# A post-norm decoder layer on one core: heads outermost with later layers behind, against batches outermost with later layers in between

**Trace summary.** One profiled execution on the slowest core, in us unless ns is written; L12 is line 12 of the kernel. 1 busy time (PEld: TensorE's weight loads), 2 busy tenths in 40 slices (PEclk: granted clock), 3 DMA queues, 4 the chain that ended last, 5 costly groups with the idle time before them and its releaser, 6 DMA issues. The chain is left out here.

```text
span 515.2 us, 9081 instructions
## 1 busy us (share of the span) xinstructions
PE 418.8 (81%) x2737; PEld 374.1 (73%) x2737; DVE 384.8 (75%) x720; ACT 242.1 (47%) x579; POOL 270.6 (53%) x326
## 2 busy tenths in 40 slices
PE   3498999899898998998989976996882543977884
PEld 2388989798787987988879866996772433766763
DVE  2493887978978879788787773447788988677586
ACT  2223757666557666566566563442403351165121
POOL 3381665746756567566574464687235040068243
PEclk9989999999999999999999998999877565889898
DMA  7635452331322513213200006200003000000010
GB/s 229 145 144 136 89 79 47 83 68 48 66 66 71 52 42 81 75 41 69 60 0 0 1 2 163 75 1 2 0 28 137 0 0 1 0 2 0 1 51 31
DMA packets 37383, 28.15 MB, mean 55 GB/s; under 512 B 6624, under 2 KB 36776, under 8 KB 36776
## 3 DMA queue, kind: packets, MB, share of 16 engines
q1 hardware_dynamic: 34736, 26.14, 20.3%
q0 software_dynamic: 2624, 1.72, 1.9%
HBM read 24.62 MB, written 3.22 MB: 54 GB/s over the span
## 5 line engine op out<-in xcount | busy, mean ns | idle before, releaser
L326 POOL TENSOR_SCALAR prob<-prob,rinv 128x256 f32<-128x256 f32 x128 | 67.8, 606 | 71.8 <-DVE rinv L659 71.8
L520 ACT ACTIVATE qk_hi<-proj,bias 128x512 fp32r<-128x512 f32 x64 | 44.0, 688 | 59.1 <-PE proj L399 58.9
L651 DVE SCALAR_TENSOR_TENSOR qk_lo<-proj,bias,qk_hi 128x512 fp32r<-128x512 f32 x64 | 47.8, 747 | 26.1 <-ACT qk_hi L520 25.4
L540 ACT ACTIVATE prob<-score,negmax 128x256 f32<-128x256 f32 x128 | 60.0, 480 | 0.1
L296 POOL TENSOR_TENSOR code<-code,scal 128x512 f32<-128x512 f32 x32 | 50.0, 1562 | 12.3 <-DMA scal<-in_L_attn_wk_scales 12.3
L397 PE MATMUL proj<-xt_hi,wqk_hi 128*128 128x512 f32 x128 | 52.2, 408 | 1.0 <-DVE qk_lo L651 1.0
L442 PE MATMUL ptp<-ident,prob 128*128 128x128 f32 x256 | 39.4, 276 | 15.2 <-POOL prob L326 15.2
L399 PE MATMUL proj<-xt_hi,wqk_lo 128*128 128x512 f32 x128 | 51.7, 404 | 0.0
L398 PE MATMUL proj<-xt_lo,wqk_hi 128*128 128x512 f32 x128 | 51.7, 404 | 0.0
L442 PEld LDWEIGHTS ptp<-ident,prob 128*128 128x128 f32 x256 | 30.0, 141 | 28.5 <-POOL prob L326 17.6
L641 DVE TENSOR_SCALAR negmax<-rowmax 128x2 f32<-128x2 f32 x64 | 48.6, 759 | 2.2
(11 more groups left out here) (242 smaller groups left out, 1349.5 us busy)
## 6 DMA issues: line engine op xcount, KB each, us to landing
table<-ot SPq DMA_DIRECT2D x1, 2052.0 KB, 6.7
code<-in_L_attn_wq_codes SPq DMA_DIRECT2D x16, 128.0 KB, 2.2
scal<-in_L_attn_wq_scales SPq DMA_DIRECT2D x64, 32.0 KB, 3.0
code<-in_L_attn_wk_codes SPq DMA_DIRECT2D x16, 128.0 KB, 3.4
scal<-in_L_attn_wk_scales SPq DMA_DIRECT2D x64, 32.0 KB, 3.8
code<-in_L_attn_wv_codes SPq DMA_DIRECT2D x8, 256.0 KB, 3.5
scal<-in_L_attn_wv_scales SPq DMA_DIRECT2D x32, 64.0 KB, 3.5
code<-in_L_attn_wo_codes SPq DMA_DIRECT2D x8, 256.0 KB, 2.6
```

The source lines that it names most:

```text
L326: pool.tensor_scalar(prob[k][:, q, :], prob[k][:, q, :], rinv[k][:, q:q + 1], 1.0, ALU.mult, ALU.mult).then_inc(prob_ready, 1)
L520: act.activation(qk_hi[par][:, m, half * 512:(half + 1) * 512], proj[QK_SLOT[t] % 2][:, :], ACT.Identity, bias=bias[:, bass.ds(m * HEADS + ...
L540: last = act.activation(prob[k][:, q, :], score[k][:, q, :], ACT.Exp, bias=negmax[k][:, q:q + 1], scale=SCALE, accum_out=rowsum[k][:, q:q ...
L651: dve.scalar_tensor_tensor(qk_lo[par][:, m, cols], proj[QK_SLOT[t] % 2][:, :], bias[:, bass.ds(m * HEADS + head, 1)], qk_hi[par][:, m, col ...
```

**Starting point.**

| What | Value |
|---|---|
| measured time | 520.02 us |
| span of the profiled execution | 515.2 us |
| TensorE busy | 418.8 us (81%), 2737 matmuls |
| VectorE busy | 384.8 us (75%) |
| ScalarE busy | 242.1 us (47%) |
| GpSimd busy | 270.6 us (53%) |
| VectorE, one low part of q or k (512 columns) | 747 ns, 64 times |
| VectorE, maxima of the scores, then their negation | 679 ns and 759 ns, 64 times each |
| VectorE, low part of the turned probabilities | 670 ns, 64 times |
| VectorE, low part of v | 691 ns, 32 times |
| VectorE, attention output with bias to SBUF | 473 ns, 64 times |

**Computes.**

```python
q, k, v = (mx(x, W) + b for W, b in qkv)          # 256 -> 16 heads x 128
a = softmax(q @ k.T / sqrt(128)) @ v              # per batch and head
x = _ln(x + mx(a, wo) + bo)                       # 2048 -> 256
# quantised expert, weights given per batch (256x256 and 256x128), SmoothQuant to int8:
#   s = sqrt(colmax|x| / colmax|w|); x/s and w*s rounded to 127 levels of their row maxima
gate, up = split(sq_linear(x, gate_up[b]))
x = _ln(x + sq_linear(silu(gate) * up, down[b]))
# top-2 of 8 experts: each expert is W plus a sparse delta scattered at mask_idx
top, at = top_k(clip(x @ gate_w.T), 2); rw = softmax(top)
vals = sum_k rw_k * (softmax(expert_atom_weights) @ atoms * sigmoid(importance))[at_k]
x = _ln(x + x @ W.T + segment_sum(x[:, cols] * vals, rows))
```

**Patch.** The kernel becomes one program, fully unrolled: 64 steps, one head of one batch each, every step cut into six slots. Batches 0 and 1 share the eight weight pairs in turn; batches 2 and 3 follow, each through eight pairs, with the five newest pairs kept in a ring of five and the others made again (14 loads for 8). q and k are projected for one head of one batch (256 rows). The out-projection of a head follows in the next step and adds to a PSUM bank that was begun with x plus bias. The later layers of a batch are cut into about 70 slots and placed by tables (`X1_AT`, `CHAIN_AT`) between the attention steps; those of the last batch come after the last step. q's weights and bias carry the softmax scale, so that the maxima are negated as they are made. Each of the attention's PSUM tensors has one bank. Sigmoid is made with Tanh where it was made with Exp, and the smoothing scales are applied along partitions before the rows are turned. The other engines' queues follow the same slots. The core of the diff:

```diff
-        def passes(eng, body, setup):
-            for t in range(3, STEPS):
-                body(-1, t)
-                setup(t)
-            for t in range(STEPS):
-                body(0, t)
-            with eng.Fori(1, PAIRS - 1) as i:
-                for t in range(STEPS):
-                    body(i, t)
-            for t in range(STEPS):
-                body(PAIRS - 1, t)
...
+RING = 5
+STAGES = 3
+UNITS = B * PAIRS
+STEPS = 2 * UNITS
+LOADS = PAIRS + 2 * (PAIRS - RING)
...
+PER = 6
+X1_AT = [181, 193, 289, 385]
+CHAIN_AT = [190, 248, 306, 389]
...
+FFN = 49
+STATS3, RSTD3, NORM3, STORE = 67, 68, 70, 71
...
+        qk_ps, v_ps = ps("qk_ps", [P, 2, S]), ps("v_ps", [P, TB, 256])
+        score, ptp = ps("score", [P, TB, S]), ps("ptp", [P, TB, S])
+        o_ps = ps("o_ps", [P, 512])
+        out_ps = [ps(f"out_ps{k}", [P, TB, D]) for k in range(2)]
+        link = ps("link", [P, 512])
...
+            def project_out(n):
+                u, par = n // 2, n % 2
+                l, b = load_of(u), batch_of(u)
+                bank = out_ps[b % 2]
+                if n == FIRST_STEP[b]:
...
+                    pe.matmul(flat(bank), ident[:, :], flat(xb[b % 2]), start=True, stop=False)
+                pe.wait_ge(o_low, n + 1)
...
+                for j in range(TB):
+                    rows = slice(j * P, (j + 1) * P)
+                    last = three(bank[:, j, :], o_hi[:, rows], o_lo[:, rows], hi[:, 3, par, :], lo[:, 3, par, :],
+                                 False, n == LAST_STEP[b] and j == TB - 1)
...
+            for n in range(FIRST, STEPS + 1):
+                if 0 <= n < STEPS:
+                    turn_probs(n)
+                tail(PER * n)
+                if 0 <= n - 1:
+                    project_out(n - 1)
+                tail(PER * n + 1)
+                if n + 3 < STEPS:
+                    project_qk(n + 3, 0)
+                tail(PER * n + 2)
+                if n + 3 < STEPS:
+                    project_qk(n + 3, 1)
+                tail(PER * n + 3)
+                if 0 <= n < STEPS:
+                    weigh(n)
+                tail(PER * n + 4)
+                if 0 <= n + 2 < STEPS:
...
+                    scores(n + 2)
+                tail(PER * n + 5)
+                if 0 <= n + 2 < STEPS:
+                    project_v((n + 2) // 2, n % 2)
+            for s in range(PER * (STEPS + 1), END):
+                tail(s)
...
+            def chunk(g, f):
+                j, c = f // CHUNKS, f % CHUNKS
...
+                if f and g < B - 1:
+                    pe.wait_ge(f_scaled, FS * g + f)
...
+            def maxima(n):
+                dve.wait_ge(score_made, n + 1)
+                dve.tensor_reduce(negmax[n % 2][:, :], score[:, :, :], AX.X, ALU.max, negate=True).then_inc(max_made, 1)
```

More of the change, by code:

```diff
@@ L68, in attention, with program @@
+WT_AT = [100, 108]
+SCATTER_AT = 39
+RAW_AT = 138
+WALL_AT = 145
+def program(nc, a, out):
+    table = nc.dram_tensor("table", (TABLE_ROWS, EXPERTS), F32, kind="Internal").ap()
+    x = a["x"]
+    codes = [a[f"L0_attn_w{m}_codes"] for m in "qkvo"]
+    scales = [a[f"L0_attn_w{m}_scales"] for m in "qkvo"]
+    bias_rows = [a[f"L0_attn_b{m}"] for m in "qkv"]
+    guw, dw = a["fside_BxS2xS2_0"], a["ctx_1024"]
     with ExitStack() as ctx:
@@ L197, in value_unit @@
[L197 to L201, removed]
+        ident, ones = sb("ident", [P, P]), sb("ones", [P, P])
+        ident_16 = sb("ident_16", [P, P], BF16)
+        w_hi_sb = [sb(f"w_hi{k}", [P, 4, KT, 256], F32R) for k in range(RING)]
+        w_lo_sb = [sb(f"w_lo{k}", [P, 4, KT, 256], F32R) for k in range(RING)]
+        code = [sb(f"code{k}", [P, 512]) for k in range(STAGES)]
@@ new lines, in program, with tenant @@
+        weight, second = sb("weight", [P, TB, EXPERTS]), sb("second", [P, TB, EXPERTS])
+        slab = sb("slab", [P, 2 * KT * (WIDE + D + EXPERTS) + 4096])
+        slab_at = nc.sbuf_base - 4 * (2 * KT * (WIDE + D + EXPERTS) + 4096)
+        places = [slab_at, slab_at]
+        def tenant(which, name, shape, dt=F32):
+            size = 2 if dt is BF16 else 4
+            for n in shape[1:]:
+                size *= n
+            places[which] += -(-size // 32) * 32
+            return nc.alloc_sbuf_tensor_at(name, shape, dt, offset=places[which] - -(-size // 32) * 32)
@@ new lines, in scatter @@
+            def scatter(t):
+                if t == 0:
+                    pool.wait_ge(zeroed, 16)
+                    pool.wait_ge(summed_made, 1)
+                    pool.wait_ge(place_made, 1)
+                else:
+                    pool.wait_ge(scattered, 16 * t)
+                pool.indirect_dma_start(
+                    out=table, out_offset=bass.IndirectOffsetOnAxis(ap=place[:, t:t + 1], axis=0),
+                    in_=summed[:, t * EXPERTS:(t + 1) * EXPERTS], in_offset=None,
+                    compute_op=ALU.add).then_inc(scattered, 16)
@@ new lines, in power, with balance @@
+            def power(tiles=range(TB)):
+                cols = slice(tiles[0], tiles[-1] + 1)
+                pool.wait_ge(var_made, powers[0] + 1)
+                powers[0] += 1
+                then(pool.tensor_scalar(base[:, cols], mv[:, cols, 1], EPS_LN, None, ALU.add))
+                pool.tensor_tensor(rstd[:, cols], base[:, cols], half_power[:, cols], ALU.pow).then_inc(rstd_made, 1)
+            powers = [0]
+            def balance(g, second):
+                n = 1 if second else KT
+                pool.wait_ge(base_made, 2 * g + second + 1)
+                then(pool.tensor_tensor(root[:, 0:n], amax[:, 2:2 + n], half_power[:, 4:4 + n], ALU.pow))
+                pool.tensor_scalar(smooth[:, 0:n], root[:, 0:n], EPS_Q, None, ALU.max).then_inc(smooth_made, 1)
@@ new lines, in tail @@
+            def tail(s):
+                for t in range(NS_TILES):
+                    if s == SCATTER_AT + PER * t:
+                        scatter(t)
+                for m in range(CHUNKS * KT):
+                    if s == WALL_AT + 4 * m + 2:
+                        wall_lower(m)
+                if s == XT2_AT + 4:
+                    add_bias(2)
+                if s == CHAIN_AT[0] + XT_NEXT + 4:
+                    add_bias(3)
+                for g in range(B):
+                    t = s - CHAIN_AT[g]
+                    if s == X1_AT[g] + RSTD:
+                        power()
+                    if t == SMOOTH:
+                        balance(g, 0)
+                    if t == SW:
+                        smooth_weights(g, 0)
+                    if t == SMOOTH2:
+                        balance(g, 1)
+                    if t == SDW:
+                        smooth_weights(g, 1)
+                    if t == RSTD2:
+                        power()
+                    for f in range(FS):
+                        if t == FFN + 2 * f + 2:
+                            add_chunk(g, f)
+                    if g < B - 1 and t == RSTD3:
+                        power()
+                    if g == B - 1 and t in (RSTD3, RSTD3 + 2):
+                        power([(t - RSTD3) // 2])
@@ L1046, in project @@
-            def project(first, last_unit):
-                for u in range(first, last_unit):
-                    heads, rows = unit_of(u)
-                    pe.wait_ge(o_lo_dve if low_by_dve(u) else o_lo_pool, low_count(u))
-                    b, j = u // UPB, u % UPB * TB // UPB
-                    for k, h in enumerate(range(heads.start, heads.stop)):
-                        last = three(banks[b // NB][:, b % NB, j * D:(j + 1) * D], o_hi[u % RING][:, k, :],
-                                     o_lo[u % RING][:, k, :], wo_hi[:, h, :], wo_lo[:, h, :], h, HEADS)
-                    last.then_inc(o_used, 1)
@@ new lines, in project_v @@
+            def project_v(u, j):
+                l, b = load_of(u), batch_of(u)
+                if j == 0:
+                    if FIRST_UNIT[l] == u:
+                        wait_low(pe, 4 * l + 2)
+                    if u:
+                        pe.wait_ge(v_low, u)
+                hi, lo = w_hi_sb[l % RING], w_lo_sb[l % RING]
+                rows = slice(j * P, (j + 1) * P)
+                for k in range(KT):
+                    last = three(v_ps[:, j, :], xt_hi[b % 2][:, k, rows], xt_lo[b % 2][:, k, rows],
+                                 hi[:, 2, k, :], lo[:, 2, k, :], k == 0, k == KT - 1)
+                if j == 1:
+                    last.then_inc(v_made, 1)
@@ new lines, in scores, with turn_probs @@
+            def scores(n):
+                pe.wait_ge(qk_low, 2 * n + 2)
+                if n:
+                    pe.wait_ge(exp_made, n)
+                hi, lo = qk_hi[n % 2], qk_lo[n % 2]
+                for q in range(TB):
+                    rows = slice(q * P, (q + 1) * P)
+                    last = three(score[:, q, :], hi[:, 0, rows], lo[:, 0, rows], hi[:, 1, :], lo[:, 1, :], True, True)
+                last.then_inc(score_made, 1)
+            def turn_probs(n):
+                pe.wait_ge(prob_made, 2 * n + 2)
```

(210 more changed lines are left out.)

2117 lines of the change are left out of this document (920 added, 1197 removed).

**Predicted.** TensorE was taken to bound the steps, with VectorE nearly as full in the second half. Head 33, steps with stalls 397 and the last batch's layers 65 summed to 495 us; it predicted 497 us, range 470 to 532.

**Effect.** The kernel now needs 10.9% more time.

The changed kernel takes 576.37 us (four runs, 575.95 to 579.9) against 520.57 us of the kernel before in the same comparison: a ratio of 1.1095, 95% interval 1.1047 to 1.1143. It is slower by 11%. The forecast was 497 us. Two single runs further down, 503.3 and 574.7 us, are more than 1.5% above the fastest of their kernels and are left out where times of kernels are compared.

What follows compares the result with a forecast made beforehand.

Steps and rivals of the forecast that it cites:

- the allowance for stalls: Steps: 12 us of stalls added to the first half's 150 us and 29 to the second half's 206.
- TensorE's work in the steps: 64 steps of 4.7 us, 300 us, plus three batches' later layers: 356 us of TensorE between first and last step.
- the prediction's own terms: TensorE: 4.7 us a step; three batches' layers 34 us expert products, 4 us routing products, about 18 us small work.
- The start: Head before the steps: stays at about 33 us, since the first 30 us hold only 13.44 us of TensorE.
- strongest way to slower: Second half: single-buffered PSUM banks and the chain's waits stop queues, 9 us a step instead of 7.3, 548 us; slower 0.17.
- halving the q and k products to 256 columns: Attention steps: costs nothing; 256-column products follow every 0.11 to 0.12 us, 512-column ones every 0.23 us.
- the last batch's exposed layers: After the last step: one batch has half the tiles but also does the first layer, 65 us in all.

Runs made afterwards that it cites:

- Two single runs further down: Both against the changed kernel: small work and TensorE work of batches 1 and 2's later layers left out, 503.3 us; expert table read six slots later, 574.7 us.

**Why the prediction was wrong.**

The prediction said 497 us, 470 to 532, and faster with a chance of 0.78; the measured time is 576 us.

**What failed is the allowance for stalls.** The prediction added up TensorE's work in the steps, 150 us for the first half and 206 us for the second, and put 12 and 29 us on it for standing. TensorE's work was right: where no layers stand between them, steps take 4.7 to 4.8 us, as forecast, and with the small operations of two batches' layers left out but every product kept, the twenty steps 43 to 62 took 128.8 us, against 131 by the prediction's own terms (20 x 4.7 and two batches' 37). The second half (steps 32 to 62) took 279 us and not 235, so that some 73 us came on top of the 206 where 29 were allowed; the first took 188 and not 162. The start was a second, smaller miss: 44 us for 33.

**The main cause of the measured outcome is that TensorE, with one fixed queue, stands at the later layers' instructions before their inputs are made or their bank is emptied, and the attention stands behind them.** In the second half its idle gaps sum to 54.8 us, 45.9 of it before instructions of the layers, and the granted clock, 1.00 in the attention before the change, falls to a mean of 0.93 with them. With the VectorE, ScalarE and GpSimd instructions of two batches' layers left out and every matmul kept, the kernel took 528.5 us for 576.4. With one batch's chain alone between the attention steps, the same instructions took 528.6 us at the given distances and 494.6 us at twice the distances. By the traces of these runs the standing costs 44 us for batches 1 and 2 (from step 43 on) and 33 us for batch 0. Without it the kernel would, by this estimate, be at 576.4 - 44 - 33 = 499 us. That this is near the forecast is in part luck: its own 41 us for stalls are then used up by the longer start and the first half. No run reached 499 us with all the work in it, and three chains at twice the distance would take 72 steps one after another, where the second half has 32.

**Why it stands.** A batch's chain of some 70 dependent slots was laid over 12 steps. At 4.8 us a step of six slots, a slot is 0.8 us. Many links of the chain are a small VectorE operation of 0.6 to 0.8 us, which must first wait for the attention's operations in VectorE's own queue, then a hand-over and a turn on TensorE. The last batch shows what a chain needs with almost nothing beside it: 63 us from step 63 to the end, that last step included, at a granted clock of 0.64. Batches 0 and 1 had 58 slots each until the next chain began, 46 us at full pace. The Trainium skill, "Trainium Architecture — The Big Picture", section "Inside one NeuronCore", says that each engine has its own instruction stream and that they synchronize only through semaphores. The trace agrees, with the 2.04 us gap at 302.9 us, in which the ready q and k projections of a later step stood behind an expert product that waited for ScalarE to empty its bank.

**The first half's 26 us over the forecast** are mostly read from the trace. The expert table's small products were in the start of the kernel before, where TensorE had time, and now stand inside steps 2 and 3: 5.09 us and 3.47 us, in part at half clock. With a weight's low part that was late and a transfer that ScalarE met too early, the steps of 11.6, 11.0, 8.9 and 9.5 us hold 22 us over four of 4.7. Only the last of these was tried: moved six slots later the step took 4.7 us. How the rest divides between products, waits and the clock was not tried.

**A term that was missing:** six weight pairs are made again for batches 2 and 3, and the prediction puts nothing on it. With that work left out the kernel took 558.2 us, 18 us less; by how much this acts through the chain's latency was not separated.

**The step that the prediction got right and priced too low in its chances:** its strongest way to slower was that the queues stop one another in each step of the second half, at 9 us a step. The measured mean is 9.0 us (278.7 over 31 steps). It gave 548 us for that, since it had the start at 33 us (measured 44, and 52 before the change) and no such loss in the first half. It named the single-buffered PSUM banks beside the chain's waits. The attention's banks are not it: without two batches' chains the steps run at 4.97 us with the same banks. The layers' own single bank has a part: 17.1 of the 54.8 us of gaps stand before expert products that wait for it to be emptied. A second bank for them was not tried, so how much the bank and how much the late emptying costs is open.

**What was right:** halving the q and k products to 256 columns cost nothing (0.12 us each), and the last batch's exposed layers took 63 us, forecast 65. That the start would be shorter than before was right too (44 us for 52), though not by how much: the DMA share in its first 30 us is 0.97 where it was 0.59, and TensorE's small load there, from which the forecast was read, was not the limit. No run tested this.

**Balance against the kernel before.** The part after the last head shrank from 207 to 63 us and the start from 52 to 44, 152 us in all; the steps grew from 256 to 467, 211 us. Of the 211 about 45 are the out-projection, which moved (384 products of 0.118 us), and the rest is three batches' layers, whose products are some 56 us by the prediction's terms, the waits around them, the weights made again and the losses of the first half.

The Trainium skill, "Perfetto Trace Analysis", section "Tensor Engine Instruction (MATMUL, LD_WEIGHTS)", says that VectorE, ScalarE and GpSimd are strictly first in, first out, and that TensorE has a limited reorder that can pull weight loads ahead of matmuls. This agrees with the trace near 187 us: ScalarE stood 4.3 us at a table read whose transfer (6.8 us) had not landed, and wrote the high parts of q and k, next in its queue, only from 192.2 us on.

**What to carry to other kernels.**

Work that is put between the steps of a full engine costs its products only if each of its instructions stands in the queue later than its input is made; so lay a dependent chain out by its latency among the other work, not by the busy time it adds, and check whether the window is long enough before the order is turned round. The chain's latency alone (63 us here, where 46 were given) is a lower bound, since between other work each link also waits behind that work in its engine's queue: the larger of the two sums for the second half, 206 us of TensorE's work and 3 x 63 = 189 us of chains, is far below the 279 us measured. Twice the distance with the same instructions is a cheap test of it, and took 34 us off here.

**What the runs showed that was not expected.**

Semaphore waits with hardly any work behind them are not free when they stand close together. In the two runs that compared one dense chain with the same chain spread, the chains of two other batches were empty but for their waits, their counts and the turns and maxima of two weight blocks; packed eight steps of a chain to a slot, they made four attention steps take 47.0 us for 19. TensorE was busy 29.75 of 48 us there, at a clock of 0.83. That each queue had to pass the others in lockstep is a reading, and was not tested by itself:

```profile
403.00:451.00 48.00, 29.75 (x180) 27.45 (x179) 17.29 (x38) 17.65 (x45) 13.45 (x15) 0.83 0.21 55
```

With the same waits and turns at their given slots the steps took 5 us, so a dependency costs by where it stands in the queues even when next to nothing is computed for it.

The clock also fell without a gap: TensorE had none from 55.67 us on, through the table's products of 8 columns (5.09 us), and from 57.8 to 64.4 us the granted clock was 0.50:

```profile
57.80:64.40 6.60, 6.60 (x31) 6.58 (x32) 3.04 (x5) 1.02 (x4) 2.18 (x3) 0.50 0.41 93
```

Where gaps came, TensorE also fell to half clock, at which a 256-column product takes 0.21 us for 0.12: the mean granted clock was 0.93 with a dense chain and 1.00 with the spread one. The Trainium skill, "TensorE: Matmul & The Clock Gate", section "Part 1: The HAM clock gate", describes a gate with two levels, 1.2 and 2.4 GHz, whose default is the lower. The trace agrees on the levels (granted 1.00 and 0.50), and shows that a gap costs more than its length: with two batches' small work left out the gaps from step 43 on fell by 30 us, TensorE's busy time for the same products by 14 us with the clock going from 0.93 to 1.00, and the stretch fell by 44 us.
